# Halving products on GpSimd before TensorE sums them, with another split of the PSUM banks

## The edit

The drives go from three PSUM banks to two, and the bank that is freed gives the sums two, which alternate from chunk to chunk. The sum of a pair now comes three steps behind (two before), the projection three more (two before), and there are four product buffers (three before). For the pairs 2 to 14 GpSimd adds the upper four of the eight states to the lower four in place, and TensorE sums four instead of eight. The products move to where diag_d was and diag_d to where they were. At the start, the second part of the dt projection is issued earlier into another bank, the copies of C use the two sum banks, and two drives instead of three are issued ahead. GATED_LAG is used by VectorE's part of the loop, for the step of the gated product.

```diff
@@ -33,8 +33,9 @@
 FC = FF // P
 FGROUPS = [(0, 512), (512, 512), (1024, 512), (1536, 256)]
 TILES = KC * BC
-DRING, SRING, PRING, QRING = 3, 4, 3, 4
-LAG, GATED_LAG, OUT_LAG = 2, 1, 2
+DRING, SRING, PRING, QRING = 3, 4, 4, 4
+LAG, GATED_LAG, OUT_LAG = 3, 2, 3
+HALVED = range(2, DUOS - 1)
 GATED = 4
 WARM = 5
 LN_EPS, RMS_EPS = 1e-5, 1e-6
@@ -88,8 +89,8 @@
 
 
 
-        drive_ps, sum_ps, out_ps, att_ps, prep_ps = [bank[0], bank[1], bank[3]], bank[2], bank[4], bank[5:7], bank[7]
-        c_ps = [sum_ps, out_ps]
+        drive_ps, sum_ps, out_ps, att_ps, prep_ps = bank[0:2], bank[2:4], bank[4], bank[5:7], bank[7]
+        c_ps = sum_ps
 
 
         ident, ones = sb("ident", [P, P]), sb("ones", [P, P])
@@ -106,8 +107,8 @@
         uw_mem.close()
         loop_mem = whole.enter_context(ExitStack())
         decay = sb("decay", [P, DRING, BC, GH, L], F32, loop_mem)
-        diag_d = sb("diag_d", [P, DC, P], F32, loop_mem)
-        sb("uw_rest", [P, KC * FF - DRING * GH * P - DC * P])
+        prod = sb("prod", [P, PRING, GH, P], F32, loop_mem)
+        assert (DRING + PRING) * GH * P <= KC * FF
         mt = [sb(f"mt{j}", [P, KC, P]) for j in range(BC)]
         x1 = sb("x1", [P, H])
         bn, mv, rstd = sb("bn", [P, KC, 6]), sb("mv", [P, 2]), sb("rstd", [P, 1])
@@ -133,7 +134,7 @@
             return sb(name, shape, dt, scan_mem)
 
         diag_hi, diag_lo = lb("diag_hi", [P, BC, NS, L], F32R), lb("diag_lo", [P, BC, NS, L], F32R)
-        prod = lb("prod", [P, PRING, GH, P])
+        diag_d = lb("diag_d", [P, DC, P])
         c_all = lb("c_all", [P, NS, P])
         wout = lb("wout", [P, DC, H])
         xt, xs, sg, y = lb("xt", [P, KC, P]), lb("xs", [P, DC, P]), lb("sg", [P, DC, P]), lb("y", [P, 2, P])
@@ -196,8 +197,8 @@
         dt_full, dt_min, dt_exp, dt_log, dt_done, du_done, du_hi, du_lo, du_t_full, du_t_done = (
             sem("dt_full"), sem("dt_min"), sem("dt_exp"), sem("dt_log"), sem("dt_done"), sem("du_done"), sem("du_hi"), sem("du_lo"),
             sem("du_t_full"), sem("du_t_done"))
-        decay_done, drive_full, scan_done, prod_done, prod_used = (
-            sem("decay_done"), sem("drive_full"), sem("scan_done"), sem("prod_done"), sem("prod_used"))
+        decay_done, drive_full, scan_done, prod_done, half_done, prod_used = (
+            sem("decay_done"), sem("drive_full"), sem("scan_done"), sem("prod_done"), sem("half_done"), sem("prod_used"))
         y_done, out_full = sem("y_done"), sem("out_full")
         att_full, att_free = sem("att_full"), [sem("att_free0"), sem("att_free1")]
         cs_hi, cs_lo, km_done, nkm_done, kdiag_done, rz_done = (
@@ -234,8 +235,9 @@
             return (prep_ps if d == DC - 1 else bank[d // 2])[:, d % 2 * P:(d % 2 + 1) * P]
 
         def dt_held(e):
-            held = drive_ps[2] if e == 1 else prep_ps
-            return [held[:, c * P:(c + 1) * P] for c in range(DT_PARTS[e][1])]
+            if e == 1:
+                return [out_ps[:, P:2 * P]]
+            return [prep_ps[:, c * P:(c + 1) * P] for c in range(DT_PARTS[e][1])]
 
         block = whole.enter_context(nc.Block())
 
@@ -361,6 +363,13 @@
                 pool.tensor_tensor(prod[:, q % PRING, :, b * L:(b + 1) * L], state[:, u % SRING, :, :],
                                    c_all[:, h * GH:(h + 1) * GH, b * L:(b + 1) * L], ALU.mult).then_inc(prod_done, 1)
 
+            def halve(q):
+
+                pool.wait_ge(prod_done, BC * (q + 1))
+                part = prod[:, q % PRING, :, :]
+                pool.tensor_tensor(part[:, 0:GH // 2, :], part[:, 0:GH // 2, :], part[:, GH // 2:GH, :],
+                                   ALU.add).then_inc(half_done, 1)
+
             def key_maxima(j):
 
                 pool.wait_ge(nkm_done, j + 1)
@@ -376,6 +385,8 @@
                         key_maxima(j)
                 if s >= 1:
                     products(s - 1)
+                    if s % BC == 0 and s // BC - 1 in HALVED:
+                        halve(s // BC - 1)
                 if s == 2 * NH * BC:
 
                     pool.wait_ge(gate_full, 2)
@@ -720,7 +731,7 @@
                 dve.wait_ge(gate_done, d // 4 + 1)
                 if d >= 2:
                     dve.wait_ge(y_used, d - 1)
-                dve.tensor_tensor(y[:, d % 2, :], sum_ps[:, 0:P], sg[:, d, :],
+                dve.tensor_tensor(y[:, d % 2, :], sum_ps[d % 2][:, 0:P], sg[:, d, :],
                                   ALU.mult).then_inc(y_done, 1)
 
             def keys(name, j, c):
@@ -978,8 +989,6 @@
                     pe.wait_ge(conv_step, (TAPS - 1) * DC)
                 else:
                     pe.wait_ge(scan_done, u - len(drive_ps) + 1)
-                if u == len(drive_ps) - 1:
-                    pe.wait_ge(dt_done, 2)
                 pe.wait_ge(du_t_done, dt_part(d) + 1)
                 if u < NH * BC:
                     pe.wait_ge(diag_done, u + 1)
@@ -993,26 +1002,29 @@
             def sum_states(q):
 
                 d, h = q // NH, q % NH
-                to = sum_ps[:, 0:P]
+                to = sum_ps[d % 2][:, 0:P]
                 if h == 0:
 
                     if d == 0:
-                        pe.wait_ge(cbc_done, NG - 1)
+                        pe.wait_ge(cbc_done, NG)
                         pe.wait_ge(diag_d_done, 1)
-                    if d > 0:
-                        pe.wait_ge(y_done, d)
+                    if d >= 2:
+                        pe.wait_ge(y_done, d - 1)
                     pe.matmul(to, diag_d[:, d, :], xs[:, d, :], start=True, stop=False)
                 pe.wait_ge(prod_done, BC * (q + 1))
-                for n in range(GH):
+                left = GH
+                if q in HALVED:
+                    pe.wait_ge(half_done, HALVED.index(q) + 1)
+                    left = GH // 2
+                for n in range(left):
                     mm = pe.matmul(to, ident[:, :], prod[:, q % PRING, n, :],
-                                   start=False, stop=(h == NH - 1 and n == GH - 1))
+                                   start=False, stop=(h == NH - 1 and n == left - 1))
                 mm.then_inc(prod_used, 1)
 
             def project_out(d):
                 pe.wait_ge(y_done, d + 1)
                 if d == 0:
                     need(pe, "wout")
-                    pe.wait_ge(cbc_done, NG)
                 mm = pe.matmul(out_ps[:, :], y[:, d % 2, :], wout[:, d, :], start=(d == 0), stop=(d == DC - 1))
                 mm.then_inc(out_full if d == DC - 1 else y_used, 1)
 
@@ -1029,8 +1041,6 @@
 
                 if g == 0:
                     pe.wait_ge(c_done, 1)
-                if g == 1:
-                    pe.wait_ge(b_lo_done, 1)
                 if g >= 2:
                     pe.wait_ge(cbc_done, g - 1)
                 for n in range(GN):
@@ -1112,19 +1122,19 @@
             need(pe, "wdt")
             pe.wait_ge(tst_done, 1)
             project_dt(0)
+            pe.wait_ge(b_lo_done, 1)
+            project_dt(1)
             pe.wait_ge(conv_step, (TAPS - 1) * DC)
-            project_dt(1)
             c_for_all(0)
             c_for_all(1)
             project_gate(3)
             du_by_token(0)
-            for u in range(len(drive_ps) - 1):
+            for u in range(len(drive_ps)):
                 drive(u)
             project_gate(4)
             project_gate(5)
             c_for_all(2)
             c_for_all(3)
-            drive(len(drive_ps) - 1)
             du_by_token(1)
             project_gate(6)
             project_gate(7)
```

## The program it belongs to

```python
def step(state, inp):
    dt_t, B_t, C_t, u_t = inp
    dA = jnp.exp(dt_t[..., None] * A)                  # A: (1024, 16)
    state = state * dA + (dt_t * u_t)[..., None] * B_t[:, None, :]
    y = jnp.einsum('bdn,bn->bd', state, C_t)           # sum over the 16 states
    return (state, y)
...
y = ys.transpose(1, 0, 2) + x * D
y = y * jax.nn.silu(gate)
return y @ W_out.T
```

## Baseline

| what | value |
|---|---|
| time, median of 3 (lowest to highest) | 184.24 us (183.38 to 184.57) |
| the profiled execution: its time / span of its slowest core | 183.95 us / 182.4 us |
| spans of the 8 cores | 179.8 to 182.4 us |
| TensorE (PE) busy | 150.6 us, 83% |
| VectorE (DVE) busy | 113.4 us, 62% |
| ScalarE (ACT) busy | 88.8 us, 49% |
| GpSimd (POOL) busy | 73.9 us, 41% |
| loop over the units on the slowest core | 47 to 117 us |

### One profiled run, no edit

How to read it: one execution, slowest core, us unless ns; L and a number is a source line. 1 busy time by engine, 2 the same in 40 slices (tenths; PEclk the granted TensorE clock), 3 DMA queues, 4 the chain that set the end, 5 groups by cost and what they waited for, 6 DMA issues and landing times.

```text
span 182.4 us, 3193 instructions; the slowest of 8 cores (179.8 to 182.4 us)
## 1 busy us (share of the span) xinstructions
PE 150.6 (83%) x877; PEld 119.8 (66%) x877; DVE 113.4 (62%) x221; ACT 88.8 (49%) x243; POOL 73.9 (41%) x85
## 2 busy tenths in 40 slices
PE   0398775997599979999899998897598978999850
PEld 0397774985388858849588887441387944888740
DVE  0037547969989899536899823349968363346442
ACT  1135536669995839755456520022447735133701
POOL 7904069625358549822256972202536200000000
PEclk9999999699879999999999999999889999999995
DMA  6799999996100100000000000199999700000001
GB/s 123 222 300 349 259 343 308 287 324 135 58 0 14 49 0 2 4 0 0 0 0 0 5 0 0 22 324 255 321 272 392 296 0 0 0 0 0 4 0 57
DMA packets 6753, 21.54 MB, mean 118 GB/s; under 512 B 3248, under 2 KB 3504, under 8 KB 5840
## 3 DMA queue, kind: packets, MB, share of 16 engines
q1 hardware_dynamic: 5152, 10.23, 19.9%
q0 software_dynamic: 864, 11.01, 18.6%
q10 hardware_dynamic: 720, 0.09, 0.3%
HBM read 21.07 MB, written 0.26 MB: 117 GB/s over the span
## 4 chain that ended last, share of the span: by engine, by line
PE 59%; DVE 16%; issue 9%; DMA 6%; ACT 5%; SPq 1%; POOL 1%; DVEq 1%; ACTq 0%; POOLq 0%
PE bank L1007 12%; PE bank L1223 7%; DMA wx<-in_w_x 6%; PE bank L988 6%; PE bank L1177 4%; PE bank L1073 4%; PE bank L1016 3%; PE bank L1244 3%; PE bank L1205 2%; PE bank L1155 2%; PE bank L1163 2%; DVE du L681 2%; PE bank L948 2%; DVE state L713 1%; SPq L245 1%
## 5 line engine op out<-in xcount | busy, mean ns | idle before, releaser
L361 POOL TENSOR_TENSOR prod<-state,c_all 128x512 f32<-128x512 f32 x32 | 41.2, 1301 | 31.8 <-DVE state L713 31.7
L481 ACT ACTIVATE decay<-dt,neg_a 128x126 f32<-128x126 f32 x128 | 39.3, 387 | 8.9 <-DVE state L713 4.9
L713 DVE TENSOR_TENSOR_SCAN state<-decay,bank 128x512 f32<-128x512 f32 x32 | 37.9, 1209 | 3.5 <-PE bank L988 1.8
L1007 PEld LDWEIGHTS bank<-prod,ident 128*128 128x128 f32 x256 | 30.8, 194 | 1.7 <-issue 1.2
L1007 PE MATMUL bank<-prod,ident 128*128 128x128 f32 x256 | 31.7, 277 | 0.0
L988 PE MATMUL bank<-diag_hi,du_t 128*128 128x512 f32 x32 | 16.7, 521 | 2.7 <-DVE state L713 2.0
L928 PE MATMUL bank<-xt,win 128*128 128x128 f32 x64 | 9.7, 318 | 7.3 <-DMA win<-in_w_in 7.3
L636 DVE SCALAR_TENSOR_TENSOR xs<-bank,cw,xs 128x126 f32<-128x126 f32 (+2 forms) x24 | 6.9, 340 | 13.5 <-ACT xs L424 13.0
L928 PEld LDWEIGHTS bank<-xt,win 128*128 128x128 f32 x64 | 9.2, 231 | 7.3 <-issue 7.3
L988 PE MATMUL bank<-diag_lo,du_t 128*128 128x512 f32 x32 | 13.1, 408 | 0.0
L396 POOL TENSOR_TENSOR eq<-xq,qr 128x512 f32<-128x512 f32 x8 | 8.3, 1041 | 10.1 <-DVE qr L835 8.9
(11 more groups left out here) (165 smaller groups left out, 284.6 us busy)
## 6 DMA issues: line engine op xcount, KB each, us to landing
win<-in_w_in SPq DMA_DIRECT2D x8, 512.0 KB, 12.0
gw<-in_gate_w POOLq DMA_DIRECT2D x2, 1792.0 KB, 17.4
uw<-in_up_w POOLq DMA_DIRECT2D x2, 1792.0 KB, 13.9
dw<-in_down_w POOLq DMA_DIRECT2D x2, 1792.0 KB, 20.9
wout<-in_w_out SPq DMA_DIRECT2D x1, 2048.0 KB, 15.2
gs_bc<-in_gate_s SPq DMA_DIRECT2D x1, 896.0 KB, 16.0
c<-in_ctx SPq DMA_DIRECT2D x4, 128.0 KB, 3.3
xt<-in_x_t SPq DMA_DIRECT2D x1, 256.0 KB, 3.6
```

The costliest lines, as they stand in the source:

```text
L361: pool.tensor_tensor(prod[:, q % PRING, :, b * L:(b + 1) * L], state[:, u % SRING, :, :], c_all[:, h * GH:(h + 1) * GH, b * L:(b + 1) * L] ...
L481: ins = act.activation(decay[:, q % DRING, :, n, 1:L], dt[:, d, :].rearrange("p (b l) -> p b l", b=BC)[:, :, 1:L], ACT.Exp, scale=neg_a[:, ...
L713: dve.tensor_tensor_scan(state[:, u % SRING, :, :].rearrange("p n l -> p (n l)"), decay[:, q % DRING, b, :, :].rearrange("p n l -> p (n l) ...
L1007: mm = pe.matmul(to, ident[:, :], prod[:, q % PRING, n, :], start=False, stop=(h == NH - 1 and n == GH - 1))
```

## A guess before measuring

TensorE was taken to set the pace (73.1 of 80 us busy); halving 13 pairs removes 11.6 us from it, of which about 3 us was to arrive, giving 181.2 us against 184.24, range 178.0 to 184.8 us.

## On the chip

The kernel now needs 2.5% more time.

The changed kernel takes 188.70 us (median of 4, 188.15 to 189.42) against 184.24 us: the ratio is 1.0252, with a 95% interval of 1.0203 to 1.0302. It is slower by 2.5%, about 4.6 us. In some executions of any of these kernels the cores of a die show a lower granted clock and the time is longer (up to 199.3 us): the ratios leave such executions out, while the medians given beside them count all. The profiled execution has a span of 187.9 us on its slowest core (182.8 to 187.9 over the cores).

What follows compares the result with a forecast made beforehand.

Steps and rivals of the forecast that it cites:

- The sizes of the work: Loop, 40 to 120 us: TensorE falls from 73.1 to about 61.5 us busy, VectorE stays 59.0, GpSimd rises to 56 to 59.5.
- a quarter to a third of the 11.6 us arrives, about 3 us: Loop: of 11.6 us of matmuls taken off TensorE, about 3 us shortens the kernel, mostly after 75 us.
- the later start of the first sums: Start of the loop: with the two drive banks it adds waits of some 4 us more than is won.
- the sentence on the other side: Strongest contrary case: GpSimd bounds the loop at 3.9 us a pair, waits are added, 186 us; slower by over 1%: chance 0.13.
- the two drive banks: Loop: a drive can be ready only one scan (1.21 us) ahead, which turns uneven work into waits of VectorE.
- The tail is unchanged: the last pair is not halved.: Behind the loop: the work there only starts earlier, and the tail keeps its length.

## Review

### Why the prediction was wrong

**The main cause of the slowdown** is the lag of a step more, by the place it gives three sums in TensorE's program, those of the pairs 0, 4 and 8: behind the transposes of du, for which TensorE has to wait. Put back ahead of them, in the kernel with everything changed but no pair halved, they take the time from 189.4 to 183.0 us (ratio to the kernel before from 1.0248 to 0.9946), and TensorE's wait for du from 6.2 to 7.4 us over the cores to 2.9 to 4.1 us. In the changed kernel itself the same edit takes it from 188.7 to 186.1 us, ratio 1.0101, so the placement is the larger part of the slowdown and not all of it. **And the halving does not make up for it**, since GpSimd's 13 additions cost what TensorE saves: when TensorE sums only four states of the 13 pairs and nobody adds the other four, the ratio goes from 1.0248 to 0.9911, and the additions take it back to 1.0252.

In ratios to the kernel before, one part added at a time:

| kernel | ratio |
|---|---|
| new banks, startup order, four product buffers | 1.0068 |
| and the lags of a step more | 1.0248 |
| and TensorE sums four states of 13 pairs, the other four left out | 0.9911 |
| and GpSimd adds the other four (the whole change) | 1.0252 |

Point by point:

- *The sizes of the work.* From 40 to 120 us TensorE was to be busy about 61.5 us, VectorE 59.0 and GpSimd 56 to 59.5 us. Measured: 64.0, 59.0 and 58.3 us. The halved sum is 0.89 us at full clock and an addition 1.29 us, both as forecast. TensorE's 2.5 us more go with its lower clock: in the chain that ended last three halved sums of the changed kernel took 1.71 to 1.86 us.
- *The step that failed: "a quarter to a third of the 11.6 us arrives, about 3 us".* It forecast how much of TensorE's relief (11.6 us of matmuls) would shorten the kernel, set shares of busy time against each other for it, and had no term for the order of TensorE's program. That order could be read: the diff takes LAG from 2 to 3, and in the kernel's loop the transposes of du come before the sum in the same step. The longer lag costs 2.2% with the old banks (187.7 us, no pair halved) and 1.8% with the new ones. The only place in the prediction for this was "the later start of the first sums" in the sentence on the other side, where together with the two drive banks and GpSimd it gave 186 us; the kernel took 188.7 us. The share itself was off too: the relief alone was worth 6.3 us, more than half, and the additions, which had a size in the prediction (13.5 to 16.9 us of GpSimd) but no cost of their own, took as much back.
- *"The tail is unchanged: the last pair is not halved."* This failed too. The last pair is not halved, but GpSimd comes to it late, because it is still adding the pairs before. Its end of the loop in the changed kernel (core 3, start and length; L370 is the addition, L363 the product):

```profile
108.19 1.27 POOL L370 TENSOR_TENSOR prod<-prod 128x512 f32<-128x512 f32 x1
109.43 2.49 POOL L363 TENSOR_TENSOR prod<-state,c_all 128x512 f32<-128x512 f32 x2
112.06 1.26 POOL L370 TENSOR_TENSOR prod<-prod 128x512 f32<-128x512 f32 x1
113.28 2.49 POOL L363 TENSOR_TENSOR prod<-state,c_all 128x512 f32<-128x512 f32 x2
```

  and in the kernel that sums four states without GpSimd's additions (core 3):

```profile
106.92 2.59 POOL L363 TENSOR_TENSOR prod<-state,c_all 128x512 f32<-128x512 f32 x2 [0.97 <-DVE state L722]
109.99 2.58 POOL L363 TENSOR_TENSOR prod<-state,c_all 128x512 f32<-128x512 f32 x2 [0.49 <-DVE state L722]
```

  There the last product ends at 112.57 us, 1.5 us after the last scan (108.57 + 2.54 us), and GpSimd waits for scans. With the additions it ends at 115.77 us, 4.2 us after the last scan (109.01 + 2.54 us), and GpSimd waits for nothing. The 8 cores agree: 1.5 us without the additions and 4.0 to 4.3 us with them. The backlog that is new, 2.8 us, is somewhat under half of the 6.3 us that the additions cost. The rest was not taken apart. A part of it lies ahead of the last scan, which in the median of the cores ends 1.6 us later with the additions (112.0 against 110.3 us); what the traces offer for that is that work of VectorE runs longer beside an addition: the chain that makes du_hl is 1.0 us longer at the second of the three transposes and 0.8 us at the third (below). The scans' wait for state buffers that GpSimd holds does not explain it: it is 1.5 us on every core in both kernels.
- *The two drive banks* were feared for their waits. With the new banks, the short lags and no pair halved the kernel took 185.06 us, ratio 1.0068, so they are a small part at most. Whether the banks, the startup order or the place of the tiles makes this 0.7% stays open.
- *The clock.* It was in no term of the prediction. It is lower in the changed kernel (0.907 to 0.950 over the cores, 0.961 to 0.987 before), but it does not decide by itself: the kernel that sums four states without additions has 0.936 to 0.946 and is faster than the kernel before.

The value of the halving hangs on what surrounds it: minus 1.4% with the old banks and the sum a step late (187.7 to 186.1 us), nothing with the new banks and late sums (ratios 1.0248 and 1.0252), plus 1.6% with the three sums well placed (183.0 to 186.1 us). Of these three settings it paid in one, where a late sum had put TensorE behind; why it did not pay with the new banks and late sums is not shown.

### What to carry to other kernels

On an engine that works in program order, a software lag is not only a distance but a place: before changing it, list which instruction comes next to which wait, and see whether the work moved had been filling one. When work goes from the busiest engine to one that is 60% as busy in the loop, count what the receiver needs per step at the end of the loop, where its backlog stands in line with everything. Try the lag by itself first: here the lags and banks with three sums placed by hand were worth 0.5%, and the halving on top lost 1.6%.

### What the runs showed of the hardware

VectorE's subtraction of two SBUF operands of 128x256 takes 0.42 us, but 1.43 us when a GpSimd addition began just before it. The changed kernel (core 2, start and length):

```profile
63.99 2.68 POOL L363 TENSOR_TENSOR prod<-state,c_all 128x512 f32<-128x512 f32 x2
...
65.72 1.10 DVE L697 CAST du_hl<-du 128x256 fp32r<-128x256 f32 x1 [0.17 <-DVE du L692]
66.81 1.26 POOL L370 TENSOR_TENSOR prod<-prod 128x512 f32<-128x512 f32 x1
66.92 1.43 DVE L699 TENSOR_TENSOR du_hl<-du,du_hl 128x256 f32<-128x256 f32 x1
```

and the kernel that sums four states without the additions (core 0):

```profile
66.59 2.68 POOL L363 TENSOR_TENSOR prod<-state,c_all 128x512 f32<-128x512 f32 x2
...
68.33 1.10 DVE L695 CAST du_hl<-du 128x256 fp32r<-128x256 f32 x1 [0.17 <-DVE du L690]
69.53 0.42 DVE L697 TENSOR_TENSOR du_hl<-du,du_hl 128x256 f32<-128x256 f32 x1
```

The cast beside the product is stretched in both (1.10 us; 0.29 us with GpSimd idle), and in the changed kernel so is a later cast beside an addition (1.10 us at 89.6 us, where it takes 0.29 us without the additions). The subtraction is stretched beside the addition and ends 0.3 us after it; no subtraction ran beside a product in the kernels compared here. VectorE's multiplication that makes du, of two SBUF operands as well, went from 0.42 us to 0.80 to 1.48 us beside products, in the kernel before too. The Trainium skill, page "SBUF — State Buffer", section "SBUF: two separate sides", says that VectorE and GpSimd share a port pair as an exclusive lock, which a VectorE instruction with two SBUF inputs needs against a GpSimd one that reads SBUF: whichever starts first has it to its end, and the other blocks. The trace agrees in that the subtraction, begun 0.11 us behind the addition, ends only after it; the 0.28 us that it still took then are less than its own 0.42 us. The operation lies on TensorE's longest wait, that for du_hl.

After TensorE had waited 3.13 us, the sum of a pair took 3.62 us instead of 1.95 us: from 46 to 50 us the granted clock was 0.50, so 1.2 instead of 2.4 GHz, where it had been 1.00 from 41 to 44 us (no pair halved, long lags, core 3). The Trainium skill, page "TensorE: Matmul & The Clock Gate", section "What's actually happening", has it that an idle TensorE falls to 1.2 GHz and knows only these two levels; the two lengths of the same 16 instructions agree with that. With the sum placed in the wait, TensorE waited 1.8 us at most for du_hl, the granted clock stayed at 1.00 from 38 to 54 us (core 3), and that of the whole kernel was 0.97 instead of 0.96 (medians of the dies: 0.972 and 0.974 against 0.959 and 0.954).
